# Linear attention: the feature map, the key bias and the low query half on other engines, and the groups written out

**Profile.** The page is one execution under the profiler, slowest core; times in us unless marked ns, Lnnn a source line. Parts: engine busy times, 40 slices in busy tenths (PEclk is TensorE's granted clock), DMA queues, the critical chain, the costliest instruction groups (busy, mean ns, idle before and its releaser), DMA issues.

```text
span 721.5 us, 16594 instructions
## 1 busy us (share of the span) xinstructions
PE 603.1 (84%) x5706; PEld 327.1 (45%) x5706; DVE 529.7 (73%) x1222; ACT 403.5 (56%) x768; POOL 384.7 (53%) x542
## 2 busy tenths in 40 slices
PE   1678899888877889999999989488788786799997
PEld 1234555555544434443443423245555554455554
DVE  4467666677474598898899788467888889767764
ACT  2336666667656466566656545464656654355642
POOL 6444545555355577768778778255556556201000
PEclk9779999999885699999999999887888888799999
DMA  5373331132000000000000000233222321001001
GB/s 164 74 165 95 75 77 31 49 75 62 4 6 28 1 0 1 2 0 0 0 0 0 0 0 1 73 75 71 55 53 71 73 73 32 1 15 30 15 29 29
DMA packets 30149, 28.94 MB, mean 40 GB/s; under 512 B 4179, under 2 KB 26625, under 8 KB 30097
## 3 DMA queue, kind: packets, MB, share of 16 engines
q1 hardware_dynamic: 28256, 25.84, 14.4%
q0 software_dynamic: 976, 2.21, 1.3%
q10 hardware_dynamic: 864, 0.20, 0.1%
HBM read 9.10 MB, written 2.10 MB: 16 GB/s over the span
## 4 chain that ended last, share of the span: by engine, by line
PE 41%; DVE 26%; issue 14%; ACT 6%; POOL 6%; DMA 3%; SPq 1%; DVEq 1%; ACTq 1%; POOLq 0%
DVE Eq L1041 5%; DVE rowmax L908 4%; PE PA L1307 4%; PE PA L1317 3%; PE PO L1349 2%; PE PB L1660 2%; DMA Qst<-QS 2%; POOL KS L761 2%; PE PB L1661 2%; PE PA L1661 2%; PE PA L1660 2%; PE M L1217 2%; PE PO L1602 2%; PE M L1361 2%; PE M L1417 2%
## 5 line engine op out<-in xcount | busy, mean ns | idle before, releaser
L740 POOL TENSOR_SCALAR_AFFINE_SELECT Eq<-Eq 128x512 f32<-128x512 f32 x128 | 78.3, 635 | 92.1 <-ACT Eq L433 92.0
L908 DVE TENSOR_REDUCE rowmax<-PA 128x4 f32<-128x512 f32 x128 | 82.3, 685 | 55.8 <-PE PA L1317 55.6
L433 ACT ACTIVATE Eq<-PB 128x512 f32<-128x512 f32 x128 | 69.9, 603 | 48.6 <-PE PB L1332 48.4
L761 POOL TENSOR_TENSOR QS<-Eq,QS 128x512 f16<-128x512 f32 x64 | 72.9, 1158 | 39.8 <-ACT QS L495 39.5
L661 POOL TENSOR_TENSOR rstd<-veps,halfneg 128x4 f32<-128x4 f32 x33 | 33.5, 1014 | 90.7 <-DVE veps L826 90.7
L761 POOL TENSOR_TENSOR KS<-Eq,KS 128x512 f16<-128x512 f32 x64 | 73.0, 1157 | 12.7 <-ACT KS L495 12.1
L495 ACT CAST QS<-Eq 128x512 f16<-128x512 f32 x64 | 38.7, 616 | 53.2 <-DVE Eq L1041 46.2
L330 ACT ACTIVATE xn<-X,shift,rstd 128x128 f32 (+1 forms) x132 | 54.1, 483 | 14.6 <-POOL shift L663 14.6
L1041 DVE TENSOR_TENSOR Eq<-XN2T,PB 128x512 f32<-128x512 f32 x80 | 53.6, 678 | 9.0 <-PE PB L1485 8.6
L1041 DVE TENSOR_TENSOR Eq<-XN2T,PA 128x512 f32<-128x512 f32 x80 | 53.6, 677 | 8.2 <-PE PA L1485 8.2
L1307 PE MATMUL PA<-maskA,idb 128*128 128x512 bf16 x128 | 48.4, 424 | 9.7 <-DVE rowmax L908 9.0
(11 more groups left out here) (259 smaller groups left out, 1576.2 us busy)
## 6 DMA issues: line engine op xcount, KB each, us to landing
Qst<-QS SPq DMA_DIRECT2D x64, 128.0 KB, 2.7
Kst<-KS SPq DMA_DIRECT2D x64, 128.0 KB, 2.7
ctxg<-in_ctxT SPq DMA_DIRECT2D x17, 256.0 KB, 3.0
out_x<-X SPq DMA_DIRECT2D x8, 256.0 KB, 2.3
We<-in_We POOLq DMA_DIRECT2D x1, 1280.0 KB, 10.7
X<-in_x SPq DMA_DIRECT2D x1, 512.0 KB, 4.6
Qst<-mT SPq DMA_DIRECT2D x32, 8.0 KB
k<-in_k POOLq DMA_DIRECT2D x1, 256.0 KB, 4.4
```

What stands on the lines that cost most here:

```text
L433: nc.scalar.activation(Eq[c % NE][:, :, :].rearrange("s q t -> s (q t)"), PB[c % 2][:, :], ACT.Exp)\
L740: g_.affine_select(out=Eq[c % NE][:, :, :], in_=Eq[c % NE][:, :, :], compare_op=ALU.is_ge, fill=0.0, base=0, pattern=[[0, QUADS], [1, T]], ...
L761: g_.tensor_tensor(xs_lo[e % SPAN], xs[e % 4], xs_hi[e % SPAN], ALU.subtract).then_inc(S["xs_low"], 1)
L908: v.reduce_max(rowmax[:, b, i, :], PA[j][:, :].rearrange("t (q s) -> t q s", q=QUADS), AX.X)\
```

**Timings so far.**

- time, median of 3 runs: 722.03 us (716.74 to 723.57)
- profiled execution, its own time and its span: 723.41 us, 721.5 us
- granted clock of TensorE, mean: 0.915
- whole span, busy: TensorE, VectorE, ScalarE, GpSimd: 603.1, 529.7, 403.5, 384.7 us
- 460 to 612 us, linear stage, busy: the same: 118.12, 123.38, 89.10, 90.27 us of 152; clock 0.84
- 506.13 to 544.44 us, one trip (two groups), busy: the same: 31.23, 32.49, 22.40, 23.17 us of 38.31; clock 0.87
- GpSimd subtraction, 128x512 to 16 bits (L761, expert stage): 1157 ns each
- GpSimd mask of one score tile (L653): 645 ns each
- GpSimd multiplication of the last query column (L651): 257 ns each

**Reference program.**

```python
def _feat(x):
    return jax.nn.elu(x) + 1.0

def step(carry, xs):                   # scanned over the tokens
    Si, Zi = carry
    q, k, v = xs
    Si = Si + jnp.einsum('bhd,bhk->bhdk', k, v)
    Zi = Zi + k
    num = jnp.einsum('bhd,bhkd->bhk', q, Si)
    Vi = num / (q * Zi + EPS_CAUSAL)   # EPS_CAUSAL = 1e-06
    return ((Si, Zi), Vi)
...
Q = (queries @ Wq + bq).reshape(N, Lq, H, -1)
Kp = (keys @ Wk + bk).reshape(N, keys.shape[1], H, -1)
V = (values @ Wv + bv).reshape(N, values.shape[1], H, -1)
V_lin = _causal_linear_attn(_feat(Q), _feat(Kp), V)
return V_lin.reshape(N, Lq, -1) @ Wo + bo
...
x = x + tanh(g_xattn[1]) * attention(layernorm(x), ctx_1024, ctx_1024)
```

**Modification.** ScalarE computes max(-z, 0) and max(z, 0) straight from the accumulator and takes exp with scale -1, so that VectorE's minima go. The key bias becomes a product of a matrix of ones with three 16-bit pieces of the bias, added in the accumulator. The low half of the queries is a subtraction on GpSimd, from a copy times 32 that ScalarE writes. Adding 1e-6 to the denominators goes to ScalarE, and their factor of 32 into `Wo1`. The mask of the odd tiles is one GpSimd instruction instead of two. In all layer norms a VectorE negation becomes a GpSimd subtraction. The eight groups are written out.

```diff
-            body(0, None, 0, None)
-            body(1, 0, 1, None)
-            with eng.Fori(0, TRIPS) as t:
...
-                for half in range(2):
-                    body(t * 2 + (half + 2), t * 2 + (half + 1), half, t)
...
-            body(None, GROUPS - 1, 0, None)
+            for n in range(GROUPS + 1):
+                body(n if n < GROUPS else None, n - 1 if n else None, n % 2)
 # ScalarE
+                def queries_sides():
+                    act.wait_ge(S["q3_ps"], n + 1)
...
+                    nc.scalar.activation(zmin["q"], M1[:, :], ACT.Relu, bias=cols[:, 6:7], scale=-1.0).then_inc(S["q3_min"], 1)
+                    nc.scalar.activation(zmax["q"], M1[:, :], ACT.Relu, bias=cols[:, 3:4]).then_inc(S["q3_max"], 1)
...
+                    nc.scalar.activation(zexp["q"], zmin["q"], ACT.Exp, scale=-1.0).then_inc(S["q3_exp"], 1)
                 def q_hi():
...
+                    nc.scalar.activation(zexp["q"], phiQ[u][:, :], ACT.Copy, scale=SCALE1).then_inc(S["q3_wide"], 1)
...
+                def keys_sides():
+                    act.wait_ge(S["k3_ps"], n + 1)
+                    if n:
+                        act.wait_ge(S["k3_phi"], n)
+                    nc.scalar.activation(zmin["k"], M1[:, :], ACT.Relu, scale=-1.0).then_inc(S["k3_min"], 1)
+                    nc.scalar.activation(zmax["k"], M1[:, :], ACT.Relu).then_inc(S["k3_max"], 1)
...
+                def denominators_eps():
+                    act.wait_ge(S["p4_den"], n + 1)
+                    nc.scalar.activation(dens[u], dens[u], ACT.Identity, bias=cols[:, 7:8]).then_inc(S["p4_eps"], 1)
...
                     if p == 1:
-                        queries_max()
+                        queries_sides()
                         values_high()
                     if p == 2:
                         queries_exp()
                     if p == 3:
                         q_hi()
+                        keys_sides()
                     if p == 4:
-                        k_exp()
+                        keys_exp()
                     if p == 6:
                         place_keys()
                     if p == 7:
+                        denominators_eps()
                         ln_norm(n + 1, n + (LN3 + 1), "t3_ps", n + 1)
 # GpSimd
-                last_query = slice(T - 1, T)
-                g_.tensor_tensor(e[:, :, last_query], e[:, :, last_query],
-                                 triT[:, last_query].unsqueeze(1).broadcast_to([T, PLACES, 1]), ALU.mult)
-                return g_.affine_select(out=e[:, :, 0:T - 1], in_=e[:, :, 0:T - 1], compare_op=ALU.is_ge, fill=0.0, base=0,
-                                        pattern=[[0, PLACES], [1, T - 1]], channel_multiplier=-1)
+                return g_.affine_select(out=e, in_=e, compare_op=ALU.is_ge, fill=0.0, base=0,
+                                        pattern=[[0, PLACES], [1, T]], channel_multiplier=-1)
...
-                g_.tensor_tensor(shift[:, :], nmean[:, :], rstd[:, :], ALU.mult).then_inc(S["ln_rstd"], 1)
+                g_.tensor_tensor(moved[:, :], mv[:, :, 0], rstd[:, :], ALU.mult).then_inc(S["ln_pow"], 1)
+                pool.wait_ge(S["ln_pow"], i * 2 + 2)
+                g_.tensor_tensor(shift[:, :], zeroT[:, :], moved[:, :], ALU.subtract).then_inc(S["ln_rstd"], 1)
...
+                def queries_low():
+                    pool.wait_ge(S["q3_hi"], n + 1)
+                    pool.wait_ge(S["q3_wide"], n + 1)
+                    g_.tensor_tensor(QS[u][:, 1, :], zexp["q"], QS[u][:, 0, :], ALU.subtract).then_inc(S["q3_lo"], 1)
...
                     if p == 4 and n is not None:
+                        queries_low()
                         phi_k()
 # VectorE
-                v.tensor_scalar_mul(nmean[:, :], mv[:, :, 0], -1.0)
...
-                step(v.tensor_scalar(dens[u], dens[u], 1e-6, SCALE1, ALU.add, ALU.mult))
-
-            def invert(u, lo, hi):
-                step(v.reciprocal(dens[u][:, lo * T:hi * T], dens[u][:, lo * T:hi * T]))
+            def invert(g, u, lo, hi):
+                dve.wait_ge(S["p4_eps"], g + 1)
+                step.later(v.reciprocal(dens[u][:, lo * T:hi * T], dens[u][:, lo * T:hi * T]))
...
-                    v.tensor_scalar(zmin["q"], M1[:, :], cols[:, 3:4], 0.0, ALU.add, ALU.min).then_inc(S["q3_min"], 1)
...
-                    v.tensor_tensor(ksum[:, :, :], M1[:, :].rearrange("t (b d) -> t b d", b=GB),
-                                    bk1[:, :].unsqueeze(1).broadcast_to([T, GB, D]), ALU.add).then_inc(S["k3_sum"], 1)
...
-                    v.tensor_scalar_min(zmin["k"], ksum[:, :, :].rearrange("t b d -> t (b d)"), 0.0)\
-                     .then_inc(S["k3_min"], 1)
...
-                    v.scalar_tensor_tensor(QS[u][:, 1, :], phiQ[u][:, :], SCALE1, QS[u][:, 0, :], ALU.mult, ALU.subtract)\
-                     .then_inc(S["q3_lo"], 1)
 # TensorE
-                    project_by_token(u, Wk1, "k3_ps")
+                    mm(M1[:, :], ONES[:, :], BK[:, :].unsqueeze(1).broadcast_to([128, GB, D]), start=True, stop=False)
+                    for b in range(GB):
+                        last = mm(M1[:, cols_of(b)], ctxg[u][:, cols_of(b)], Wk1[:, :], start=False, stop=b == GB - 1)
+                    last.then_inc(S["k3_ps"], 1)
```

More of the change, by code:

```diff
@@ L102, in build @@
         rstd = sb("rstd", [T, GB])
-        nmean = sb("nmean", [T, GB])
+        moved = sb("moved", [T, GB])
         shift = sb("shift", [T, GB])
+        zeroT = sb("zeroT", [T, GB])
         xn = sb("xn", [T, GB, D])
@@ L144, in build @@
         phiK = sb("phiK", [T, GB, D])
-        ksum = sb("ksum", [T, GB, D])
         Wq0 = sb("Wq0", [D, D]); Wk0 = sb("Wk0", [D, D]); Wv0 = sb("Wv0", [D, D]); Wo0 = sb("Wo0", [D, D])
         Wq1 = sb("Wq1", [D, D]); Wk1 = sb("Wk1", [D, D]); Wv1 = sb("Wv1", [D, D]); Wo1 = sb("Wo1", [D, D])
-        cols = sb("cols", [128, 6])
+        cols = sb("cols", [128, 8])
         bvrep = sb("bvrep", [D, T])
@@ L156, in build @@
         BE = sb("BE", [128, PARTS, D], BF16)
+        bkcut = sb("bkcut", [128, D], BF16)
+        BK = sb("BK", [128, D], BF16); ONES = sb("ONES", [128, T], BF16)
         k0 = sb("k0", [D, 2, FF], U8); k1 = sb("k1", [128, FC, FF], U8); k2 = sb("k2", [128, FC, D], U8)
@@ L198, in build, with attention_schedule @@
         LN4 = LN3 + GROUPS + EXTRA
-        TRIPS = (GROUPS - 2) // 2
         def known(n, least):
             return isinstance(n, int) and n < least
-        def attention_schedule(eng, body, step=None, steps=0):
-            body(0, None, 0, None)
-            body(1, 0, 1, None)
-            with eng.Fori(0, TRIPS) as t:
-                if step:
-                    step.enter(t, 2 * steps)
-                for half in range(2):
-                    body(t * 2 + (half + 2), t * 2 + (half + 1), half, t)
-            if step:
-                step.leave(TRIPS)
-            body(None, GROUPS - 1, 0, None)
+        def attention_schedule(body):
+            for n in range(GROUPS + 1):
+                body(n if n < GROUPS else None, n - 1 if n else None, n % 2)
         def uses(n):
@@ L226, in splits, with stacked4 @@
             return e // SPAN * SPLIT + min(e % SPAN, SPLIT - 1) + 1
+        def stacked4(n):
+            return STACKED4 + (n // 2 + 1) * PER_QUAD
         def column(src):
@@ L284, in next_ctx, with linear_group @@
                 sp.dma_start(ctxg[1 - u][:, :], group(a["ctxT"], n + 1, W)).then_inc(S[f"ctx1_in{1 - u}"], 16)
-            def linear_group(n, g, u, t):
+            def linear_group(n, g, u):
                 if n is None:
@@ L300, in linear_group @@
                     stack(Qst, QS[u], u, q)
-            attention_schedule(sp, linear_group)
+            attention_schedule(linear_group)
             sp.wait_ge(S["ctx1_in0"], 16 * 5)
@@ L530, in _, with linear_group, queries_exp @@
             mix_group(GROUPS - 1, False, False)
-            def linear_group(n, g, u, t):
+            def linear_group(n, g, u):
+                def queries_sides():
+                    act.wait_ge(S["q3_ps"], n + 1)
+                    if n == 0:
+                        act.wait_ge(S["prep_rest"], 2)
+                    else:
+                        act.wait_ge(S["q3_phi"], n)
+                    nc.scalar.activation(zmin["q"], M1[:, :], ACT.Relu, bias=cols[:, 6:7], scale=-1.0).then_inc(S["q3_min"], 1)
+                    nc.scalar.activation(zmax["q"], M1[:, :], ACT.Relu, bias=cols[:, 3:4]).then_inc(S["q3_max"], 1)
+                def queries_exp():
+                    act.wait_ge(S["q3_min"], n + 1)
+                    if n:
+                        act.wait_ge(S["q3_lo"], n)
+                    nc.scalar.activation(zexp["q"], zmin["q"], ACT.Exp, scale=-1.0).then_inc(S["q3_exp"], 1)
                 def q_hi():
@@ L536, in q_hi, with keys_exp @@
                                          scale=SCALE1).then_inc(S["q3_hi"], 1)
-                def k_exp():
-                    act.wait_ge(S["k3_min"], n + 1)
[L540 to L544, removed]
```

(94 more changed lines are left out.)

**Effect.** The kernel now needs 0.97% more time.

The changed kernel takes 727.92 us, median of 8 runs (722.25 to 732.75), against 723.66 us of the kernel before, measured with it (716.74 to 727.48). The ratio, taken over the fast runs of both, is 1.0097 with a 95% interval from 1.0052 to 1.0142 (the two medians alone give 1.0059): some 0.5% to 1.4% slower.

The account below looks back on a forecast made before the run. No engine is full in the linear stage; VectorE is nearest a limit, but a latency loop keeps more of its length. Savings of 4.4 and some 5 us, less about 1.5, make 722 - 8 = 714 us, range 700 to 727.

Parts of the forecast that it names:

- the rival that the prediction named at 730 us: Linear stage: ScalarE's longer block delays GpSimd's subtraction and transfers 1 us a group, denominator pass delays normalisation; slower, chance 0.18.
- a loop of latencies: Linear stage, each group: projection, feature map, high and low half, then transfers the next scores need; keeps more of its length.
- The estimate of the loop: Linear stage: 18.6 us a group against 19.15, so 0.55 times 8, 4.4 us saved.
- the end of the low half at 540.2: Middle group: after the high half at 535.98, copies, mask and a 1.16 us subtraction end about where the low half was.
- less time spent on VectorE queues and register arithmetic: Linear stage loop: reason given alongside the estimate of 18.6 us a group against 19.15; no separate size.
- two copies of 1.3 us against a minimum and a copy of 1.3: Ahead of the low half: two successive ScalarE copies, about 1.3 us, replace a VectorE minimum and one copy, 1.3.
- Some 5 us: Linear stage: VectorE's shorter output path and the written-out groups may add some 5 us of saving.
- The 1.5 us set aside: Preparations and one more GpSimd step in each normalisation take back about 1.5 us.

**Why the prediction was wrong.**

The prediction was 714 us with a range of 700 to 727, from a faster linear stage; the measured median is 727.92 us, against 723.66 before. The stage, from the first group's query transfer to the last's, became 5.35 us longer. The time ends near the rival that the prediction named at 730 us, "if ScalarE's longer block ahead of the score copy holds up GpSimd's subtraction and the transfers by 1 us in each group, with the denominator pass delaying the normalisation". Both holds are in the trace, but not at that price: the low half comes 3.1 us later in the first group and 0.22 in each of the others, and the denominator pass costs 1.3 us, in the first group. That the total came so near 730 is in part luck, since TensorE's clock, which no rival had, cost more than either.

**What sets the stage.** The prediction said that each group turns in a loop of latencies, from the query transfer that lets a group's scores start to the transfer that the next group needs, and that VectorE's load does not set the pace. That holds: VectorE lost 33.8 us of work over the span and the stage became 5.35 us longer. The loop of one middle group, from the timelines of four kernels (the last two are the changed kernel with the low half back on VectorE, and with GpSimd's subtraction moved ahead of the mask), in us:

| from | before | changed | low half on VectorE | low half ahead of the mask |
|---|---|---|---|---|
| scores start, to the end of the query projection | 4.11 | 4.91 | 4.10 | 3.95 |
| to the end of the high half | 6.29 | 5.82 | 5.82 | 5.82 |
| to the end of the low half | 3.58 | 3.80 | 1.29 | 1.86 |
| to the next scores | 5.22 | 5.14 | 5.21 | 5.10 |
| sum | 19.20 | 19.67 | 16.42 | 16.73 |

And the whole stage, the seven distances from the end of one group's low half to the next's added up, from the same timelines:

| from the end of a low half | before | changed | low half on VectorE | low half ahead of the mask |
|---|---|---|---|---|
| to the start of TensorE's transposes | 47.2 | 45.0 | 49.2 | 48.5 |
| to the end of the query projection | 20.8 | 26.8 | 23.1 | 21.2 |
| to the end of the high half | 43.7 | 40.9 | 41.3 | 41.3 |
| to the end of the next low half | 22.2 | 26.6 | 8.5 | 13.0 |
| sum | 133.9 | 139.3 | 122.1 | 123.9 |

Against the kernel before, the changed one gains 2.1 and 2.9 us in the first and third line, and loses 6.0 in the second and 4.4 in the fourth.

**The main cause.** The low half, which ends no sooner after the high half than it did, but 4.4 us later over the stage. Before, in the middle group, the low half ended 3.58 us after the high half, held up by VectorE's queue and by its own 1.38 us. The change took it off that queue and put it into GpSimd's, behind a mask that waits for a score copy of ScalarE, which stands behind the wide copy and two key copies: 3.80 us. A wait on one engine's order was exchanged for an equal wait on two others', and in the first group, where there had been none, for a new one. With nothing but the order on GpSimd changed, the subtraction ahead of that mask, the kernel takes 711.43 us, ratio to before 0.9868 (0.9770 to 0.9967); with the low half back on VectorE, whose queue the change had cleared, 711.46 us, ratio 0.9880 (0.9813 to 0.9947). The second loss, 6.0 us between the transposes and the end of the query projection, goes with TensorE's clock, which is taken up below; with the subtraction moved ahead of the mask 5.5 us of it are gone too, so the reordering's gain is of both kinds.

**The step that failed.** The estimate of the loop, 18.6 us a group against 19.15, taken eight times. For the middle groups the prediction laid the right chain, and put the end of the low half at 540.2 in the time of the old trace, 4.2 us after the high half, against 539.57 before; measured were 3.80 us, against 3.58. That is later, and yet it estimated the loop 0.55 us shorter, crediting "less time spent on VectorE queues and register arithmetic", for which it had no row, and it had no term for TensorE's clock. The last six distances between query transfers measured 119.04 us against 117.62: 0.24 us more for each, and not 0.55 less. The loop did gain something in these six groups, 3.5 us ahead of the transposes, whose cause was not isolated, and 2.4 between the projection and the high half; in the one of them whose query projection ran at 2.4 GHz throughout it measured 18.29. (From the projection to the high half the prediction set two copies of 1.3 us against a minimum and a copy of 1.3; the copies took 1.27, but the old pair had taken 1.48, from 529.82 to 531.30.) The low half took back 1.3 of it, and the stretch from the transposes to the end of the projection, for the most part at 1.2 GHz, 5.95.

```profile
529.82 0.75 DVE L1117 TENSOR_SCALAR XN2T<-M,cols 128x512 f32<-128x512 f32 x1 [0.94 <-PE M L1561]
```

**The term that was missing.** The stretch from the first query transfer to the second went from 16.30 to 20.23 us, 3.9 of the stage's 5.35. The prediction multiplied one middle trip by eight. In this first group VectorE has no reciprocals and no normalisation of an earlier group to do, so before the change the low half ended 0.7 us after the high half; on GpSimd it takes the same 3.8 us as in every group, which is 3.1 of the 3.9. In the same group the normalised input comes late, because ScalarE now adds 1e-6 to the denominators ahead of the layer norm, and has to wait for them. From the changed kernel's ScalarE and TensorE, in two views:

```profile
473.12 0.72 ACT L562 ACTIVATE den<-den,cols 128x512 f32<-128x512 f32 x1 [1.96 <-DVE den L1115]
473.75 1.63 ACT L324 ACTIVATE xn<-X,shift,rstd 128x128 f32<-128x128 f32 x4
```

```profile
475.44 1.11 PE L1213 MATMUL M<-idf,xn 128*128 128x128 f32 x4 [1.10 <-ACT xn L324]
```

TensorE's transposes wait 1.10 us there, and start 1.3 us later after the transfer than before; an earlier high half gives back 0.5. With this addition back on VectorE the first stretch is 1.3 us shorter, and the whole kernel takes 723.41 us, ratio 0.9996 (0.9942 to 1.0050).

**The other credits.** "Some 5 us" from a shorter output path on VectorE and from written-out groups came from no row. The eight groups alone written out, in the kernel before, are worth 0.42% (interval 0.07% to 0.77%), 718.21 us; what they are worth inside the changed kernel was not tried. The 1.5 us set aside for the preparations and the longer normalisation can't be seen: the start of the expert stage's last copy varies from 447.8 to 458.3 us between four kernels with the same code up to there.

**Is it TensorE's clock?** In part. Over the whole stage the granted clock is higher after the change than before, 0.87 against 0.83 (last column but two; ahead of it busy us of TensorE, its weight loads, VectorE, ScalarE and GpSimd, behind it the DMAs), first of the kernel before, then of the changed one:

```profile
463.51:597.43 133.92, 107.71 (x1480) 70.78 (x1480) 106.85 (x215) 78.85 (x160) 79.40 (x143) 0.83 0.30 71
```

```profile
468.77:608.04 139.27, 103.73 (x1493) 67.31 (x1495) 80.89 (x173) 95.66 (x188) 74.97 (x102) 0.87 0.29 68
```

But the mean does not tell where the slow stretches fall. Before, the query projection took 1.12 us in each of the last five groups that the stage prepares, at a granted clock of 1.00 (2.4 GHz); in the changed kernel it took 1.71, 2.08, 1.13, 2.00 and 2.08 us in the same five, at 0.64, 0.50, 1.00, 0.55 and 0.50 (1.2 GHz). The second and third of these, stretches of their projections and TensorE's timeline of each group from its first scores:

```profile
538.52:540.60 2.08, 2.08 (x7) 1.05 (x4) 0.65 (x1) 0.00 (x0) 0.54 (x1) 0.50 0.00 0
557.75:558.88 1.13, 1.13 (x7) 0.65 (x4) 1.08 (x2) 0.28 (x1) 0.64 (x1) 1.00 0.00 0
```

```profile
535.69 0.40 PE L1232 MATMUL PB<-Qst,Kst 32*128 32x128 f16 x8 [1.81 <-DMA Qst<-QS]
...
537.51 1.08 PE L1596 MATMUL PO<-Oraw,Vpad 128*32 128x128 f32 x16
538.52 2.08 PE L1552 MATMUL M<-xnT,Wq 128*128 128x512 f32 x2
...
555.36 0.40 PE L1232 MATMUL PB<-Qst,Kst 32*128 32x128 f16 x8 [1.81 <-DMA Qst<-QS]
...
557.18 0.64 PE L1596 MATMUL PO<-Oraw,Vpad 128*32 128x128 f32 x16
557.75 1.13 PE L1552 MATMUL M<-xnT,Wq 128*128 128x512 f32 x2
```

The loops of these two take 19.67 and 18.29 us, and the whole difference lies in the projection (0.95) and in the products with the keys just ahead of it (0.44). In the kernel before, with its projections at 2.4 GHz, these five loops took 18.50 to 19.82. So the clock took back in the later groups what the change had gained there, while the first group's loss has nothing to do with it: the projection there takes 2.07 us before and 2.08 after. This is read from one execution of each kernel, and no run held the clock fixed. Why it fell there is open: TensorE had waited 1.81 us for the transfer ahead of both of these projections, so the wait alone does not decide it. In the two kernels with an earlier low half the wait is 0.94 and 0.79 us in the middle group, the projection takes 1.12, and the stage's clock is 0.89 and 0.88.

**What to carry to other kernels.**

Where no engine is full, follow one buffer round the loop from the transfer that starts a group to the transfer that the next group needs, and ask of each moved instruction what stands ahead of it in its new engine's order, and what that waits for; the busy time that it frees elsewhere counts for nothing unless it lies on that loop. An instruction on that chain goes ahead of one that waits for another engine: here the same work in another order was worth some 2.3% (1.0097 against 0.9868, each to the kernel before). Do the sum for the first group too: without an earlier group's work it has other queues. And read the clock at the instructions on the loop: a stage's mean can rise while they get slower.

**What the runs showed of the hardware.**

The same VectorE subtraction of 128x512 took 1.38 us in the six middle groups of the kernel before and 0.69 to 0.71 elsewhere. In one of the six it started at 538.18, while GpSimd's addition of two SBUF tensors ran from 537.75 to 539.02, and ended 0.54 us after that; in all six it ended 0.54 or 0.55 us after such an addition. With the low half back on VectorE in the changed kernel it starts 0.15 us before such an addition ends and takes 0.70. The Trainium skill, "SBUF — State Buffer", section "SBUF: two separate sides", says that a VectorE instruction with two SBUF inputs and a GpSimd instruction that reads SBUF share a port pair, which whoever starts first holds for the whole instruction. The trace agrees for the first case; 0.15 us of overlap cost nothing that can be seen, and the first case fits that too, since 0.69 us of work that ends 0.54 us after the addition overlaps it by 0.15. So part of what the change freed on VectorE was such a wait and not work, about 0.69 us in each of six groups; that the port pair is the reason was not tried by itself.
